# A two-layer graph-attention, routed feed-forward and Mamba-2 kernel: weights loaded in two lists, separate counts for x channels and B, C rows, and B and C tiles of 128 rows

**Profile.** One profiled execution on the slowest core, in us unless ns is written; L12 is line 12 of the kernel. 1 busy time (PEld: TensorE's weight loads), 2 busy tenths in 40 slices (PEclk: granted clock), 3 DMA queues, 4 the chain that ended last, 5 costly groups with the idle time before them and its releaser, 6 DMA issues.

```text
span 3813.7 us, 63923 instructions
## 1 busy us (share of the span) xinstructions
PE 3655.0 (96%) x21016; PEld 3164.8 (83%) x21016; DVE 2967.6 (78%) x7729; ACT 2366.4 (62%) x5314; POOL 996.7 (26%) x1819
## 2 busy tenths in 40 slices
PE   4799999999999999999999999999999999999985
PEld 3588888888888888888888888888888888888864
DVE  3468788787788788878878878778878887887875
ACT  1356666666666666666666666666666666666654
POOL 0022322322222232232232232222223223223222
PEclk7899999999999999999999999999999999999987
DMA  3001001101100100100100100110010010010000
GB/s 100 12 17 40 28 30 39 39 20 39 39 28 30 39 28 30 39 28 30 39 28 30 39 35 23 39 39 27 31 39 28 30 39 28 30 39 28 31 29 31
DMA packets 73763, 126.85 MB, mean 33 GB/s; under 512 B 9984, under 2 KB 64128, under 8 KB 65536
## 3 DMA queue, kind: packets, MB, share of 16 engines
q1 hardware_dynamic: 71168, 125.36, 9.4%
q10 hardware_dynamic: 2560, 1.06, 0.1%
HBM read 109.10 MB, written 17.30 MB: 33 GB/s over the span
## 4 chain that ended last, share of the span: by engine, by line
PE 75%; DVE 16%; ACT 4%; issue 3%; SPq 1%; POOL 0%; DVEq 0%; DMA 0%; POOLq 0%
PE A L1193 12%; PE M L1329 7%; PE A L1213 6%; PE A L1231 6%; PE Q L1317 6%; PE M L1363 6%; PE M L1422 6%; PE A L1278 3%; PE A L1240 3%; PE Q L1240 3%; PE Q L1278 3%; DVE ga_ L978 2%; DVE acc L1025 2%; PE M L1392 2%; PE A L1223 2%
## 5 line engine op out<-in xcount | busy, mean ns | idle before, releaser
L1193 PE MATMUL A<-w_fc,o1T 128*128 128x256 f32 (+1 forms) x2048 | 462.7, 384 | 22.2 <-DVE low L737 18.4
L1193 PEld LDWEIGHTS A<-w_fc,o1T 128*128 128x128 f32 x2048 | 383.6, 190 | 84.3 <-DVE low L737 18.8
L427 POOL TENSOR_TENSOR var_m<-mv_m,epsilon 128x2 f32<-128x2 f32 x64 | 12.7, 198 | 1414.5 <-DVE mv_m L807 1414.5
L704 ACT ACTIVATE dec<-cumB,cumcol 128x256 f32<-128x256 f32 (+1 forms) x1024 | 367.1, 445 | 0.0
L1016 DVE SCALAR_TENSOR_TENSOR acc<-M,w_conv,acc 128x255 f32<-128x255 f32 (+2 forms) x768 | 315.2, 472 | 0.0
L1329 PE MATMUL M<-xT_m,w_in 128*128 128x256 f32 x1280 | 297.5, 379 | 0.8 <-DVE tz L1058 0.5
L1213 PE MATMUL A<-h,low 128*128 128x257 f32 (+1 forms) x1024 | 254.9, 393 | 22.4 <-DVE low L848 14.0
L1329 PEld LDWEIGHTS M<-xT_m,w_in 128*128 128x128 f32 x1280 | 237.7, 190 | 32.1 <-DVE tz L1058 2.0
L1310 PE MATMUL Q<-selT,w_up 128*128 128x128 f32 x2048 | 249.5, 275 | 0.9 <-ACT selT L640 0.9
L1058 DVE SCALAR_TENSOR_TENSOR tz<-tz,M 128x512 f32<-128x512 f32 x128 | 88.1, 688 | 202.6 <-ACT tz L687 202.6
L1317 PE MATMUL Q<-w_down,gsq 128*128 128x256 f32 x1024 | 237.7, 386 | 7.6 <-DVE gsq L989 7.6
(11 more groups left out here) (233 smaller groups left out, 8842.1 us busy)
## 6 DMA issues: line engine op xcount, KB each, us to landing
cumB<-cum_dram SPq DMA_DIRECT2D x64, 1024.0 KB, 4.6
x_in<-in_x SPq DMA_DIRECT2D x64, 256.0 KB, 2.7
x<-in_x SPq DMA_DIRECT2D x64, 256.0 KB, 3.0
out<-x3b SPq DMA_DIRECT2D x64, 256.0 KB, 2.9
w_mlp<-in_L_gnn_mlp_w SPq DMA_DIRECT2D x2, 512.0 KB, 9.3
w_fc<-in_L_gnn_W_fc SPq DMA_DIRECT2D x2, 512.0 KB, 9.5
w_up<-in_L_ffn_w SPq DMA_DIRECT2D x1, 1024.0 KB, 10.9
w_down<-in_L_ffn_w SPq DMA_DIRECT2D x1, 1024.0 KB, 13.2
```

The costliest lines, as they stand in the source:

```text
L704: last = nc.scalar.activation(dec[:, h, :], columns[:, h, :], ACT.Relu, bias=cumcol[:, i, h:h + 1], scale=-1.0)
L1193: last = nc.tensor.matmul(rows1(half, u, 2), o1T[:, k, u * P:(u + 1) * P], w_fc[:, k, half, 0:D + 2 * i], start=(k == 0), stop=(k == KH - 1))
```

**Timings so far.**

| what | before |
|---|---|
| time, median of 3 runs (lowest, highest) | 3816.63 us (3815.44, 3817.17) |
| profiled execution: its time, its span | 3815.46 us, 3813.7 us |
| mean granted TensorE clock | 0.982 |
| busy: PE, PEld, DVE, ACT, POOL | 96%, 83%, 78%, 62%, 26% |
| chain that ended last | PE 75%, DVE 16%, ACT 4%, issue 3%, SPq 1% |
| first transposes of W_out (L1139), which wait for the last weights | at 64.52 us |

**Reference program.**

```python
x = x + L0_gnn(layernorm(x), adj)     # mlp1, attention over all rows (W_fc, a_fc), mlp2, attention masked by adj (W_hand, a_hand)
x = x + L0_ffn(layernorm(x))          # route: the 127 rows with the largest weights go through w1, gelu, w2
x = x + L1_gnn(layernorm(x), adj)     # masked attention (W, a)
x = x + L1_ffn(layernorm(x))          # Mamba-2 block, one chunk of 256:

z, xBC, dt = split(x @ W_in)          # 512, 512 + 64 + 64, 8 columns
xBC = silu(causal_conv(xBC, 4 taps))
xh, B, C = split(xBC)                 # 8 heads x 64 channels; 64 rows of state each for B and C
dt = softplus(dt + dt_bias); cum = cumsum(dt * -exp(A_log))
Y = (C B^T * exp(segsum(dA))) (xh * dt) + xh * D
out = rmsnorm(Y * silu(z)) * norm_w @ W_out @ W_lin + b_lin
```

**Change tried.** SyncE loads w_mlp1, a_fc and the two halves of w_fc behind x of batch 1, then x of batch 2, and the other weights behind that. Four broadcast loads (a_fc, a_hand, w_route, c_down) go from ScalarE's queue to SyncE's, and five small ones (c_conv, n_col, w_conv, the two of d_col) the other way; A_log is counted with the loads of the first attention layers, and ScalarE's first `a_mlp2` no longer waits for the last list. `m_silu` counts xc by itself, as soon as it is written, and B and C in a new count, for which `m_cb` and ScalarE's `m_xbc_a` wait. The tiles of B and C have 128 rows in place of 64, and GpSimd clears them once at the start, so that the two matmuls of `m_cb` contract over 128 rows, 64 of them zero.

```diff
-        bT = sb("bT", [DS, N])
-        cT = sb("cT", [DS, N])
+        bT = sb("bT", [P, N])
+        cT = sb("cT", [P, N])
...
-        LOADS_MLP1, LOADS_FC, LOADS_B, LOADS_Q, LOADS_M = 32, 48, 80, 96, 256
+        LOADS_MLP1, LOADS_FC, LOADS_B, LOADS_Q, LOADS_M = 32, 48, 96, 96, 240
...
-            def weights():
+            def first_weights():
                 sp.dma_start(w_mlp1[:], rows_of(mlp1_w)).then_inc(got_mlp1, 16)
+                with nc.allow_non_contiguous_dma("a row for all partitions, once"):
+                    sp.dma_start(a_fc_b[:], a_fc.rearrange("(s n) o -> (n o) s", s=1).rearrange("n s -> s n")
+                                 .partition_broadcast(P).rearrange("q s (h n) -> q (s h) n", h=2)).then_inc(got_fc, 16)
                 for half in range(H // D):
                     sp.dma_start(w_fc[:, :, half, 0:D], rows_of(W_fc[:, half * D:(half + 1) * D])).then_inc(got_fc, 16)
+
+            def other_weights():
                 sp.dma_start(adj_i.bitcast(I32), adj.rearrange("(u p) n -> p u n", p=P)).then_inc(got_b, 16)
                 sp.dma_start(w_mlp2[:], rows_of(mlp2_w)).then_inc(got_b, 16)
...
                 sp.dma_start(x_in[:], x[b - 1].rearrange("(u p) d -> p u d", p=P)).then_inc(x_loaded, 16)
                 if isinstance(b, int) and b == 1:
-                    weights()
+                    first_weights()
+                if isinstance(b, int) and b == 2:
+                    other_weights()
...
                 nc.gpsimd.memset(cumT[:], 0.0)
+                nc.gpsimd.memset(bT[:], 0.0)
+                nc.gpsimd.memset(cT[:], 0.0)
...
             def first_a_mlp2():
                 act.wait_ge(got_b, LOADS_B)
-                act.wait_ge(got_m, LOADS_M)
...
             def m_xbc_a(b):
-                before(act, S["xc_ready"], b)
+                before(act, S["bc_ready"], b)
...
                 nc.vector.scalar_tensor_tensor(out=xc[:, 0:KI, :], in0=th[:, 0:KI, :], scalar=1.0, in1=c[:, 0:KI, :],
+                                               op0=ALU.add, op1=ALU.mult).then_inc(S["xc_ready"], 1)
+                nc.vector.scalar_tensor_tensor(out=bT[0:DS, :], in0=th[0:DS, KI, :], scalar=1.0, in1=c[0:DS, KI, :],
                                                op0=ALU.add, op1=ALU.mult)
-                nc.vector.scalar_tensor_tensor(out=bT[:], in0=th[0:DS, KI, :], scalar=1.0, in1=c[0:DS, KI, :],
-                                               op0=ALU.add, op1=ALU.mult)
-                nc.vector.scalar_tensor_tensor(out=cT[:], in0=th[DS:, KI, :], scalar=1.0, in1=c[DS:, KI, :],
-                                               op0=ALU.add, op1=ALU.mult).then_inc(S["xc_ready"], 1)
+                nc.vector.scalar_tensor_tensor(out=cT[0:DS, :], in0=th[DS:, KI, :], scalar=1.0, in1=c[DS:, KI, :],
+                                               op0=ALU.add, op1=ALU.mult).then_inc(S["bc_ready"], 1)
...
             def m_cb(b):
-                pe.wait_ge(S["xc_ready"], b)
+                pe.wait_ge(S["bc_ready"], b)
```

More of the change, by code:

```diff
@@ L236, in gnn_ffn_mamba_kernel @@
             x2_ready x3_ready
-            xbc_ps acc_ready conv th_ready xc_ready
+            xbc_ps acc_ready conv th_ready xc_ready bc_ready
             dt_ps dt_a_ready dt_abs dt_e_ready dt_chain dt_ready dA_ps cumT_ready cumc_ps cumcol_ready
@@ L323, in weights @@
                 sp.dma_start(w_hand[:, :, 0:D], rows_of(W_hand)).then_inc(got_b, 16)
[L324 to L329, removed]
+                with nc.allow_non_contiguous_dma("rows for all partitions, once"):
+                    sp.dma_start(a_hand_b[:, 0, :], a_hand.rearrange("n o -> o n").partition_broadcast(P)
+                                 .rearrange("q o n -> q (o n)")).then_inc(got_b, 16)
+                    sp.dma_start(a_log_s, row(A_log)).then_inc(got_b, 16)
+                    sp.dma_start(w_up[:], rows_of(w1)).then_inc(got_q, 16)
+                    sp.dma_start(w_down[:], rows_of(w2)).then_inc(got_q, 16)
+                    sp.dma_start(w_route[:], row(wr.rearrange("n o -> (n o)"))).then_inc(got_q, 16)
+                    sp.dma_start(c_down[:], row(b2)).then_inc(got_q, 16)
+                    sp.dma_start(w_out_s, rows_of(W_out)).then_inc(got_m, 16)
+                    sp.dma_start(w_lin_s, rows_of(W_lin)).then_inc(got_m, 16)
+                    sp.dma_start(w_gat[:, :, 0:D], rows_of(gW)).then_inc(got_m, 16)
@@ L330, in weights @@
                     sp.dma_start(a_gat_b[:, 0, :], ga.rearrange("n o -> o n").partition_broadcast(P)
                                  .rearrange("q o n -> q (o n)")).then_inc(got_m, 16)
[L332 to L337, removed]
@@ L338, in weights @@
                     for at, start, width in ((Z0, 0, DI), (DT0, DI + XBC, NH), (X0, DI, XBC)):
                         sp.dma_start(w_in[:, :, at:at + width], rows_of(W_in[:, start:start + width])).then_inc(got_m, 16)
-                    sp.dma_start(w_conv[:], conv_w.rearrange("(k p) t -> p k t", p=P)).then_inc(got_m, 16)
-                    sp.dma_start(c_conv[:], col(conv_b, KX)).then_inc(got_m, 16)
                     sp.dma_start(c_lin[:], row(b_lin)).then_inc(got_m, 16)
@@ L501, in biases @@
                 with nc.allow_non_contiguous_dma("parameters, once"):
-                    act.dma_start(a_fc_b[:], a_fc.rearrange("(s n) o -> (n o) s", s=1).rearrange("n s -> s n")
-                                  .partition_broadcast(P).rearrange("q s (h n) -> q (s h) n", h=2)).then_inc(got_fc, 16)
                     act.dma_start(c_mlp1[:], col(mlp1_b, KH)).then_inc(got_mlp1, 16)
-                    act.dma_start(a_hand_b[:, 0, :], a_hand.rearrange("n o -> o n").partition_broadcast(P)
-                                  .rearrange("q o n -> q (o n)")).then_inc(got_b, 16)
                     act.dma_start(c_mlp2[:], col(mlp2_b, KD)).then_inc(got_b, 16)
-                    act.dma_start(w_route[:], row(wr.rearrange("n o -> (n o)"))).then_inc(got_q, 16)
+                    act.dma_start(c_up[:], col(b1, KF)).then_inc(got_q, 16)
                     act.dma_start(c_route[:], row(br)).then_inc(got_q, 16)
-                    act.dma_start(c_up[:], col(b1, KF)).then_inc(got_q, 16)
-                    act.dma_start(c_down[:], row(b2)).then_inc(got_q, 16)
+                    act.dma_start(c_conv[:], col(conv_b, KX)).then_inc(got_m, 16)
+                    act.dma_start(n_col[:], col(norm_w, KI)).then_inc(got_m, 16)
+                    act.dma_start(w_conv[:], conv_w.rearrange("(k p) t -> p k t", p=P)).then_inc(got_m, 16)
+                    for half in range(2):
+                        act.dma_start(d_col[half * HD:(half + 1) * HD, :],
+                                      D_skip.rearrange("(k a) -> a k", a=2)[half:half + 1, :].partition_broadcast(HD)
+                                      .rearrange("q a k -> q (a k)")).then_inc(got_m, 16)
             def first_a_mlp1():
```

**After the run.** Run time went down by 1.7%.

The kernel after takes 3752.3 us (median of four runs, 3750.67 to 3752.71) against 3816.03 us of the kernel before in the same comparison: a ratio of 0.9831, 95% interval 0.9819 to 0.9844.

The account below looks back on a forecast made before the run. The prediction took TensorE to bound the 64 turns. From 3816.6 us it took 38 (18 at the start, 14 for the wait for B and C, 6 for the padding), giving about 3779 us, range 3758 to 3797.

Parts of the forecast that it names:

- the wait for B and C: In the turns, m_xrow no longer waits for B and C: 14 us saved, part coming back as another wait.
- that of the padding: First matmul of m_cb, 480 ns a record at the median, nears 376 with 128 rows: up to 13 us, 6 counted.
- The start: Before the second half of a_fc of batch 1, TensorE's whole 18.4 us idle goes as x loads earlier: 18 us counted.
- The rival on the slow side: Turns gain 0.5 us TensorE waits, 32 us in all; start gives back only 12: about 3837 us; slower given 0.02.

**Why the forecast of 3779 us was too high.**

**The cause.** The change saves 64 us in three nearly equal parts, of which the forecast had one right. Alone, the two lists of weights save 20.7 us, the separate counts 23.2 us and the padding of B and C 23.0 us. Together that would be 66.9 us; some 3 us of it come back when the last two act at once. The two steps that failed are the size of the wait for B and C, forecast at 14 us, and that of the padding, forecast at 6.

**The start was forecast rightly at 18 us, in part by luck.** The step said that VectorE stood for x of batch 2, which came behind all the weights, that TensorE stood 18.4 us behind VectorE, and that the other weights would still land in time. The 18.4 us are gone, and by the first product of C and B the kernel after is 18.9 us ahead. With the lists alone the kernel took 3795.61 us against 3816.31, and its turn stayed at 56.53 us. Two shifts that nobody forecast nearly cancel. ScalarE's small loads now take its queue until 11.9 us, so the first turned x is copied later, TensorE waits 5.1 us for it where it waited 0.8, and the attention matmuls of batch 1 start at 21.11 us and not at 18.93. On the other side, the second half of those matmuls, behind the 18.4 us in which TensorE stood, had taken 5.38 us, with a granted clock of 0.50 (1.2 GHz) until 44.3 us; now both halves together take 7.17 us at 1.00 (2.4 GHz), 1.9 us less than the 3.69 and 5.38 before. The load of x, too, went out at 7.56 us and not at the forecast 9.5, but took 5.6 us to its first use and not 3.8, so the statistics started at 13.18 us where 13.5 was forecast.

**The wait for B and C was mis-sized: 14 us forecast, 23.2 measured.** The step took the shown idle time of the matmuls, 14.9 us in the middle of the run, as what could be won, and expected part of it to come back. But the row shows only the time in which no matmul is recorded. In a turn in the middle of the run that is 0.20 us, while the transposes of the x channels, which stood in the wait, started 0.37 us later after the matmuls ahead than without it. With the wait their first weight load and first matmul start together, 0.20 us behind the recorded end of the matmul ahead; without it the load starts 0.21 us ahead of its matmul, and that one 0.17 us before the recorded end of the matmul ahead. So the overlap of 0.17 us with the work before is lost on top of the 0.20 us. With the separate counts alone a turn fell by 0.41 us, from 56.53 to 56.12, and the kernel by 23.2 us; little came back in that run: a new wait of TensorE further on, 4 us of shown idle time in some 26 turns, moved the starts by only 0.02 to 0.03 us a time. The row of the weight loads, 39.3 us for the same wait, was too high by 16 us, as the matmuls' row was too low by 8; only the starts of the matmuls, run against run, gave the size.

**The padding was mis-sized by far: 6 us forecast, 23.0 measured.** The step looked at the first of the two matmuls of B and C alone, two records a turn that took 480 ns at the median and 376 at the least, took 13 us as what 128 records could give, and allowed half of it. The 13 us were misread: in a turn only one of the two records takes 480 ns, the other 376, so their lengths held some 6.7 us, and the 6 came near that by chance.

```profile
L1385 PE MATMUL M<-cT,bT x2: 376/428/480, 1506.0 to 1506.3; 64*128 64x256 f32 x2
```

With the padding alone a turn fell by 0.39 us, of which about 0.11 lies between the first matmul of B and C and the second. The rest, which the step put at nothing, is with the neighbours: 0.08 us from the transposes ahead, 0.09 from the second matmul to the attention matmuls behind, and 0.09 in those, which were not touched. What costs is to go from matmuls over 128 rows to matmuls over 64 and back. Two runs tell that from other explanations. With 96 rows in place of 128 the kernel took 3750.0 us in one run, as fast as with 128, and its turn is the same, so operands of fewer than 128 rows are not what costs. With one of the two matmuls back at 64 rows it took 3772.3 us against 3752.3, and the starts around it lie 0.39 us further apart, as much as padding both had won, so the cost goes by change of row count and not by matmul. In that run the weight loads of the 64-row matmul stood 22.5 us in all: they start together with their matmul, not 0.21 us ahead of it under the matmul before.

The Trainium skill, page "TensorEngine Tiling (Array Packing)", section "Tiling Modes", says that changing the tiling mode, not just the tile, drains TensorE, and lists tiles of 64 rows as a mode of their own. The traces agree: the lost time is where a drain would put it, on both sides of the 64-row matmuls, 0.39 us in all, and 96 rows, which don't fit such a tile, cost nothing. That the 64-row matmuls run in that mode no trace shows by name.

**What came back.** The three savings are not quite additive: 66.9 us against 63.7. The intervals of the runs, some 6 us either way, are too wide to show that; the turn shows it, which fell by 0.73 us and not by 0.41 + 0.39 = 0.80. In the kernel after, the weight loads of the feed-forward's second matmul wait 22.2 us in 62 turns for VectorE's last product of the gelu, where one wait of 3.5 us stood before, and that step takes 3.51 us to the next in place of 3.46. In 62 turns those 0.05 us are 3 us, the difference between the sum of the parts and the whole. That product itself waits 21.1 us in 61 turns for ScalarE's tanh, so what limits the turn next is the gelu's way over ScalarE and VectorE.

**The rival on the slow side** was that the earlier m_xrow makes new waits of 0.5 us a turn and that the later weights hold up the masks. The only new wait of TensorE found is the one of 0.05 us, and the masks were made at 41.21 us and not at 59.05.

**What to carry to other kernels.**

Where an engine that overlaps its work waits briefly in each turn, take the price of the wait from the distance of starts across it, held against the same pair of steps where they run without a wait: the shown idle time of 0.20 us stood for 0.41. Short matmuls over 64 rows among full ones are to be priced with their neighbours; filling two 64-row operands up with zeros removed 0.39 us of a turn of 56.5 without changing any other instruction of the turn. And in a queue of start-up loads, put in front what the first engine in the chain stands for, even where it is data for the next batch: the two lists, which bring one 256 KB load forward, gave 20.7 us. That run also moved nine loads between two queues and dropped a wait of ScalarE; these were not run apart.

**What the runs showed of the hardware that was not expected.**

A matmul that contracts over 64 rows among matmuls over 128 costs about 0.39 us for the way in and out, here two matmuls or one, while its own steady length is the same (376 ns at the least with 64 rows, 379 with 128). Over 96 rows there is no such cost, in the one run made; 65 to 95 rows were not run. Part of it shows up in the next group: its first record takes 0.48 us and not 0.38, which reads as if the padding had made the attention matmuls faster by 0.1 us of 7.2. In both kernels the weight loads of `m_y` (the product of the decay matrix with x and dt), whose weights have 64 columns, also stand for nothing that the profile shows (20.2 us in 61 turns); whether that is a cost of the same kind no run shows.
